# A filler matmul of 448 columns, made 432 columns wide, in an attention and feed-forward layer

## What was changed

The filler's moving operand and its output become 432 columns wide instead of 448. Everything else, the number of fillers and their places among it, stays.

```diff
                 def emit_warm():
                     prog.do("tensor", lambda e: e.matmul(
-                        pwarm[:, 0:448], identb, xn_own[:, 0:448],
+                        pwarm[:, 0:432], identb, xn_own[:, 0:432],
                         start=True, stop=True),
                         waits=[(sv, marks.get("stat_v", 0)), (sa, m_xn_a),
                                (sg, m_init)])
```

## The computation

```python
xn = layernorm(x)                                  # x: (4, 4096, 1024), f32
# differential attention, 16 heads with 2 x 32 query/key dims and 64 value dims
aw = softmax(einsum('bhqd,bhkd->bhqk', q, k))      # 32 half heads, 4096 keys
aw = aw[:, :, 0] - lam * aw[:, :, 1]
attn = einsum('bhqk,bhkd->bhqd', aw, v)
attn = attn * rsqrt(mean(attn*attn) + EPS) * g * (1 - LAMBDA_INIT)
attn = attn.reshape(b, t, 1024) @ Wo.T
# feed-forward: 1024 -> 4096 (gated), 4096 -> 4096, 4096 -> 4096, 4096 -> 1024
h = silu(tlin(xn, w1, s1)) * tlin(xn, w2, s2)
h = gelu(tlin(h, h1, h1_s)); h = gelu(tlin(h, h2, h2_s))
return x + attn + tlin(h, w3, w3_s)
```

## Baseline

| | |
|---|---|
| time, two runs | 6505.53 and 6919.29 us |
| the profiled execution, its own time | 6525.34 us |
| its span on the slowest core | 6523.8 us (the cores: 6491.6 to 6523.8) |
| TensorE matmul busy | 5877.0 us, 90% |
| ScalarE busy | 2792.0 us, 43% |
| VectorE busy | 1531.1 us, 23% |
| chain that ended last, by engine | TensorE 75%, VectorE 15%, ScalarE 5% |
| the filler's share of that chain | 12% |
| mean granted TensorE clock, by core | 0.940 to 0.945 |

### One profiled run, no edit

One profiled execution on the slowest core, in us unless ns is written; L12 is line 12 of the kernel. 1 busy time (PEld: TensorE's weight loads), 2 busy tenths in 40 slices (PEclk: granted clock), 3 DMA queues, 4 the chain that ended last, 5 costly groups with the idle time before them and its releaser, 6 DMA issues.

```text
span 6523.8 us, 71702 instructions; the slowest of 8 cores (6491.6 to 6523.8 us)
## 1 busy us (share of the span) xinstructions
PE 5877.0 (90%) x26176; PEld 2285.8 (35%) x26176; DVE 1531.1 (23%) x2062; ACT 2792.0 (43%) x2888; POOL 169.9 (3%) x325
## 2 busy tenths in 40 slices
PE   2699899899898998998998999999999899999997
PEld 1233233233232332332332334444444344444443
DVE  7423323332333233333333331000000110000001
ACT  3387477576684884775766731100000011000000
POOL 0000000000000000000000001000000010000000
PEclk9899899899898998998998999999999889999998
DMA  2100000000000000000000014544444445444453
GB/s 85 32 1 1 7 1 4 4 1 7 1 1 7 1 1 7 1 4 10 1 1 1 1 59 78 84 75 77 78 75 88 96 65 84 78 78 74 75 87 91
DMA packets 76596, 247.95 MB, mean 38 GB/s; under 512 B 8608, under 2 KB 25056, under 8 KB 57824
## 3 DMA queue, kind: packets, MB, share of 16 engines
q0 software_dynamic: 44000, 193.03, 18.5%
q1 hardware_dynamic: 32256, 50.35, 2.3%
HBM read 419.50 MB, written 16.78 MB: 67 GB/s over the span
## 4 chain that ended last, share of the span: by engine, by line
PE 75%; DVE 15%; ACT 5%; issue 3%; DVEq 0%; DMA 0%; ACTq 0%; SPq 0%
PE pM L911 27%; PE psS L516 12%; PE psO L532 5%; PE psO L536 5%; PE psA L391 4%; PE psA L558 4%; PE psB L558 4%; PE pM L844 4%; PE pM L857 4%; PE pM L984 4%; ACT e L572 3%; DVE rows L615 3%; DVE rows L606 3%; DVE smll L479 2%; PE psA L709 1%
## 5 line engine op out<-in xcount | busy, mean ns | idle before, releaser
L911 PE MATMUL pM<-a,hbT 128*128 128x512 bf16 x8192 | 1771.9, 379 | 8.9 <-DVE a L876 6.1
L516 PE MATMUL psS<-xn_own,identb 128*128 128x448 bf16 x4128 | 1528.1, 370 | 0.0
L572 ACT ACTIVATE e<-psA,bias_gp 128x1024 bf16<-128x1024 f32 x1024 | 1140.8, 1114 | 350.1 <-PE psA L558 256.7
L572 ACT ACTIVATE e<-psB,bias_gp 128x1024 bf16<-128x1024 f32 x1024 | 1140.8, 1114 | 222.5 <-PE psB L558 118.8
L911 PEld LDWEIGHTS pM<-a,hbT 128*128 128x128 bf16 x8192 | 802.1, 98 | 978.7 <-issue 14.9
L532 PE MATMUL psO<-e,vgt 128*65 128x512 bf16 x2048 | 804.0, 393 | 48.7 <-DVE o1s L596 48.4
L536 PE MATMUL psO<-e,vgt 128*65 128x512 bf16 x2048 | 801.2, 391 | 0.0
L516 PEld LDWEIGHTS psS<-xn_own,identb 128*128 128x128 bf16 x4128 | 405.9, 98 | 748.8 <-issue 563.9
L1009 DVE TENSOR_TENSOR f3s<-f3s,asld 128x1024 f32<-128x1024 f32 x16 | 19.6, 1225 | 2042.1 <-ACT f3s L1003 2042.1
L558 PE MATMUL psA<-qg,kg 32*128 32x512 bf16 x2048 | 411.9, 398 | 53.4 <-ACT e L572 53.2
L924 ACT ACTIVATE a<-pM,h2ss 128x1024 bf16<-128x1024 f32 x64 | 71.3, 1114 | 815.9 <-PE pM L911 815.9
(11 more groups left out here) (122 smaller groups left out, 3229.6 us busy)
## 6 DMA issues: line engine op xcount, KB each, us to landing
hbT<-h POOLq DMA_DIRECT2D x128, 1024.0 KB, 10.0
w12b<-w POOLq DMA_DIRECT2D x128, 256.0 KB, 5.2
ph0x<-x SPq DMA_DIRECT2D x32, 512.0 KB, 3.3
hbT<-w POOLq DMA_DIRECT2D x16, 1024.0 KB, 10.0
xldp<-x SPq DMA_DIRECT2D x128, 64.0 KB, 2.0
asld<-attn_scr SPq DMA_DIRECT2D x16, 512.0 KB, 4.6
out<-outT SPq DMA_DIRECT2D x16, 512.0 KB, 2.9
attn_scr<-wosb SPq DMA_DIRECT2D x16, 256.0 KB, 2.7
```

The source lines that it names most:

```text
L516: prog.do("tensor", lambda e: e.matmul(pwarm[:, 0:448], identb, xn_own[:, 0:448], start=True, stop=True), waits=[(sv, marks.get("stat_v", ...
L572: e.activation(e01[kp3], Sps, AF.Exp, bias=bias_gp[:, p:p + 1]),
L911: ic=ic, hc=hc, srcap=srcap: e.matmul(pp[:, 512 * hc:512 * (hc + 1)], w[:, 128 * ic:128 * (ic + 1)], srcap[:, TCH * ic + 512 * hc: TCH * i ...
```

## Measured

Run time stayed within half a per cent, down by 0.33%.

| | before | after |
|---|---|---|
| median of all runs | 6777.05 us (37 runs) | 6647.85 us (38 runs) |
| fastest run | 6503.49 us | 6485.92 us |
| ratio of comparable runs | 1 | 0.9967 (95% interval 0.9958 to 0.9976) |
| profiled execution, spans of its cores | 6491.6 to 6523.8 us | 6470.2 to 6497.9 us |
| mean granted TensorE clock, by core | 0.940 to 0.945 | 0.940 to 0.945 |

By these the change is worth 0.33%: 21 us of 6500.

The account below looks back on a forecast made before the run. TensorE was taken to bound the attention loop: 29 us from fillers plus 2 us at half clock, less 7 us wait and 4 us clock falls, net 20 us from 6505.5 us, about 6486 us; predicted 6488 us, range 6445 to 6545.

Parts of the forecast that it names:

- The prediction's mechanism: In the attention loop TensorE sets the pace, so a shorter chain of matmuls is paid out in full.
- forecast of 20 us: Whole kernel: net gain of 31 - 7 - 4 = 20 us, 0.3%.
- the base of the sum: Whole kernel: the undisturbed 6505.5 us, from which the net gain leads to about 6486 us.
- ScalarE's 1.11 us leave room for 0.1 us an iteration: Attention iteration of 1.24 us: ScalarE's exponential needs 1.11 us, so savings count until about 0.1 us is gone.
- 7 ns a filler, 29 us: Fillers on TensorE's chain: sixteen columns less are about 7 ns at full clock, times 4128 fillers, 29 us.
- 2 us more for the time at half clock: Fillers in the attention part at half speed, where the saving doubles: 2 us added, 31 us in all.
- the pause takes 7 us back: Ninth tile of each block, waiting for VectorE's reciprocals: 8 iterations' savings turn into wait, 64 x 8 x 14 ns.
- 4 us for more or longer falls of the clock: At the pauses, each grown by 0.1 us or 6%: 4 us allowed for a few more or longer clock falls.
- The strongest way to the other side: Attention loop: narrower fillers count as less active, clock falls, costing some 130 us: 6620 us; slower by over 2%: 0.05.

## Looking back

### Why the prediction was right, and where it was wrong

The main cause of the measured outcome, shown: in the attention loop TensorE sets the pace, and its queue runs 32 columns less in each of 2048 iterations. At full clock each of the two fillers holds the queue for 7 ns less (200 to 193 ns and 285 to 278 ns), 4096 x 16 columns / 2.4 GHz = 27 us in all. Once a block TensorE pauses for a reciprocal of VectorE; with these pauses taken away from both kernels, where nothing else differed, the cores without a lowered clock took 6272.0 us with 432 columns and 6297.3 us with 448: 25.3 us. With the pauses in place the same step gave a ratio of 0.9967 (0.9958 to 0.9976), 21 us, and 21 us again when both kernels were run a second time. The Trainium skill, page "TensorE: Matmul & The Clock Gate", section "Back-to-back issue gap", puts the distance between isolated matmuls at the columns over 2.4 GHz plus a constant. By that rule 16 columns are 6.7 ns, and the trace agrees.

The prediction's mechanism held, and so did its forecast of 20 us. Its time did not: it stated 6445 to 6545 us, and the median of all runs was 6647.85 us. Step by step:

- The step that failed is the base of the sum. The prediction took 6505.5 us, the lower of the two times before, as "undisturbed", subtracted 20 us and built its range around that. It put what a lowered clock on a die adds at nothing, and gave no reason, though the other of the two times was 6919.29 us. In its place the runs showed a median of 6777.05 us before and 6647.85 us after, 274 and 162 us above the fastest run of each, since 21 of 38 runs after the change came out above the stated range. The 129 us between the two medians are likewise not the change: side by side it gave 21 us. One such execution was profiled, with 448 columns and the pauses taken away: four cores had a granted clock of 0.81 for about 3280 us of it and took some 6855 us, the other four never had that clock and took 6299 us. What sets that clock off stays open.
- That TensorE sets the pace, and that ScalarE's 1.11 us leave room for 0.1 us an iteration, was right for this step. It isn't a sharp edge, though. With 384 columns and no pauses the iteration's median fell by 53 ns, but the kernel gained only 82 us of 109, while TensorE's waits for the exponential and the copy grew by 20 us. Already the change itself added 3.4 us to these waits, a term that the sum had not.
- 7 ns a filler, 29 us, and 2 us more for the time at half clock, 31 us together: the right mechanism, sized somewhat too large. 0.20 us over 448 columns overstates a column, since the distance holds a fixed part of some 13 ns; a column is 0.42 ns. It came to 27 us by the columns and to 25.3 us as measured alone.
- That the pause takes 7 us back, because TensorE saves time in 8 iterations before it while VectorE gets no faster: too large. The pause grew by 0.065 us, not 0.1 us. Between the copy that starts VectorE's chain, for which TensorE waits too, and the matmul that waits for the chain's end lie five iterations, not eight, so 64 x 5 x 13 ns = 4 us at most, and the sum of the pauses grew by 1.4 us in the profiled execution.
- 4 us for more or longer falls of the clock: not shown. The profiled execution had 11 us more half-clock time in the blocks; blocks with such time took 0.42 us longer for each us of it (0.47 by the medians of those with 3.4 us), so this is worth 5 us of that execution. But over many runs the half-clock time of the span was 732 and 734 us after against 731 and 726 us before, of which only the second pair was measured side by side: a cost between nothing and 4 us, which stays open.
- That the forecast net of 20 us, or 0.31%, comes so near the measured 21 us, or 0.33%, is partly luck: the gain and what comes back were both taken too large, and the errors offset each other.
- The strongest way to the other side, that fewer columns alone let the clock fall, is refuted without pauses: half-clock time 522, 520 and 521 us with 448, 432 and 384 columns. With the pauses in place it did not show at 432 columns.

What the change leaves untouched is nearly ten times as large. Once the matmul that spreads VectorE's row of factors over 64 partitions no longer waited for a reciprocal that it doesn't read, the kernel took 6297.3 us instead of 6500.5 us, a ratio of 0.9674 (0.9657 to 0.969). The pauses gave 131 - 20 = 111 us of it; 197 us less at half clock inside the blocks, at 0.42 to 0.47 us lost for each, give an estimated 83 to 93 us. The sum, 194 to 204 us, covers nearly all or all of the 203 us measured.

### What to carry to other kernels

Price a filler, or any short matmul in a loop that TensorE bounds, by the distance to the next start and not by its duration or busy share, and take the fixed part off before dividing by columns. Then ask which waits are timed by another engine: what TensorE saves between the event that starts that engine and the matmul that waits for it comes back as a longer wait. Before trimming filler, look at what the longest waits really need; here the mark that one matmul waits for was set one VectorE instruction late, and that cost 3.3%, ten times what the trimming gave.

### What the runs showed that was not expected

- The falls of the clock in the loop hang on one pause of about 2.4 us from start to start. Of 39 falls a core nearly all began within 2.5 us of the matmul behind it; without the pause at most one a core was left. The Trainium skill, page "TensorE: Matmul & The Clock Gate", section "HAM oscillation — how this bites in real kernels", says of a kernel that waits some 3 to 5 us for DMA between stretches of matmuls that its clock falls in these waits, and that restructuring the loop keeps it up. The trace agrees in kind, and shows the falls already at pauses shorter than those: TensorE was idle for 2.06 us in the one shown.
- The half-clock time doesn't follow the pause's length in order. With pauses of 2.37, 2.44, 2.50 and 2.64 us it was 726 to 731, 732 to 734, 701 and 785 us over the span. So 416 columns were faster than 384 (6445.9 and 6454.9 us): by the clock alone the one gained about 12 us and the other lost about 25, estimated at 0.42 to 0.47 us for each us at half clock. Why 416 has less was not settled.
- Without the pause the kernel is steadier at 448 and 432 columns: the mean spans of single undisturbed dies lay between 6493.5 and 6504.8 us with the pause and between 6294.5 and 6299.2 us without at 448, between 6469.8 and 6496.6 us against 6270.4 and 6273.4 us at 432. At 384 columns that doesn't hold: 6453.5 to 6456.0 us with the pause, 6213.4 to 6218.6 us without.
